# The gate product of a linear attention moves from GpSimd to VectorE, and the head norm is done pair by pair

### What is the reference?

```python
def _L1_attn_ref(x, Wq, Wk, Wv, Wu, Wo):       # 16 heads of 16 channels
    q, k, v, u = (x @ W, in heads, for W in (Wq, Wk, Wv, Wu))
    q = relu(q) / 4;  k = relu(k) / 4;  u = silu(u)
    kv  = einsum('bhlk,bhlv->bhkv', k, v)
    out = einsum('bhlk,bhkv->bhlv', q, kv)
    out = srms_norm(out) * u      # per token and head: out / sqrt(mean(out**2)), times the gate
    return out @ Wo
```

### What was edited?

ScalarE's copy of the attention output and GpSimd's product are gone; VectorE multiplies the attention output by the gate straight from PSUM (`times_u`). On VectorE the first pair's head norm and gate are complete before the second pair's sum begins, and the low part of the first turned pair (`output_lo(0)`) stands after the second pair's `times_u` and before the rest of its head norm.

```diff
 (ScalarE)
                 act.activation(sq[:, two, :], tiles_of((0, 2)[pair]), ACT.Square).then_inc(S["c_sq"], 1)
-                act.activation(obuf[:, two, :], tiles_of((0, 2)[pair]), ACT.Copy).then_inc(S["c_ocopied"], 1)

 (VectorE)
+            def times_u(pair):
+                two = slice(pair * PT, (pair + 1) * PT)
+                dve.wait_ge(S["c_sq"], pair + 1)
+                dve.wait_ge(S["c_ucopied"], pair + 1)
+                dve.tensor_tensor(obuf[:, two, :], tiles_of((0, 2)[pair]), us[:, two, :], ALU.mult) \
+                    .then_inc(S["c_ou"], 1)

             head_sum(0)
             head_rstd(0, 0)
+            times_u(0)
+            for k in range(1, HEAD_OPS):
+                head_rstd(0, k)
+            gate(0)
             head_sum(1)
             head_rstd(1, 0)
-            for pair in range(2):
-                for k in range(1, HEAD_OPS):
-                    head_rstd(pair, k)
-                gate(pair)
+            times_u(1)
             output_lo(0)
+            for k in range(1, HEAD_OPS):
+                head_rstd(1, k)
+            gate(1)

 (GpSimd)
-            for pair in range(2):
-                pool.wait_ge(S["c_ucopied"], pair + 1)
-                pool.wait_ge(S["c_ocopied"], pair + 1)
-                two = slice(pair * PT, (pair + 1) * PT)
-                pool.tensor_tensor(obuf[:, two, :], obuf[:, two, :], us[:, two, :], ALU.mult).then_inc(S["c_ou"], 1)
```

More of the change, by code:

```diff
@@ L241, in build_program @@
                  "wc_hi wc_lo c_q c_kv c_u c_qhi c_qlo c_kvhi c_kvlo c_ucopied c_state c_masked c_sthi c_stlo "
-                 "c_o c_sq c_ocopied c_ou c_hsum c_hrstd0 c_root c_hrstd1 c_gated o_turned o_hi o_lo wo_done "
+                 "c_o c_sq c_ou c_hsum c_hrstd0 c_root c_hrstd1 c_gated o_turned o_hi o_lo wo_done "
                  "w1_hi w1_lo w2_hi w2_lo sel_hi rt_hi rt_lo r_consts r_bias r_scores r_scored r_best r_found "
```

### What did one profiled run look like?

One profiled execution on the slowest core, in us unless ns is written; L12 is line 12 of the kernel. 1 busy time (PEld: TensorE's weight loads), 2 busy tenths in 40 slices (PEclk: granted clock), 3 DMA queues, 4 the chain that ended last, 5 costly groups with the idle time before them and its releaser, 6 DMA issues.

```text
span 277.7 us, 4034 instructions; the slowest of 8 cores (275.2 to 277.7 us)
## 1 busy us (share of the span) xinstructions
PE 258.8 (93%) x1439; PEld 215.1 (77%) x1439; DVE 179.7 (65%) x401; ACT 122.6 (44%) x214; POOL 95.4 (34%) x131
## 2 busy tenths in 40 slices
PE   6699797999999999999999999999989969999991
PEld 4588457888888888888888888988875639678890
DVE  4589886988989664257863433588437775523445
ACT  1489833465546434135242346534336314513412
POOL 3067457776687720014900035031003253000002
PEclk9689999999999999999999999999997999989998
DMA  6943300133330041000000480000000000000002
GB/s 150 253 114 114 113 0 2 59 113 105 84 98 0 2 144 45 2 0 0 0 2 0 148 286 2 0 2 0 2 0 0 0 1 2 0 0 2 0 0 76
DMA packets 8466, 13.35 MB, mean 48 GB/s; under 512 B 1376, under 2 KB 7536, under 8 KB 8192
## 3 DMA queue, kind: packets, MB, share of 16 engines
q1 hardware_dynamic: 8448, 13.11, 15.9%
HBM read 12.58 MB, written 0.52 MB: 47 GB/s over the span
## 4 chain that ended last, share of the span: by engine, by line
PE 79%; DVE 7%; ACT 4%; issue 4%; DMA 2%; POOL 2%; SPq 1%; DVEq 0%; POOLq 0%; ACTq 0%
PE ps L331 25%; PE ps L333 24%; PE ps L332 23%; PE ps L347 3%; DMA bq<-bqkv 2%; PE ps L341 2%; PE ps L574 2%; ACT qT L716 1%; DVE xn L878 1%; DVE xl L886 1%; DVE hsum L1139 1%; ACT xh L648 1%; POOL weight L1349 1%; DVE obuf L1158 1%; DVE ps L963 0%
## 5 line engine op out<-in xcount | busy, mean ns | idle before, releaser
L331 PE MATMUL ps<-xl,wfh 128*128 128x512 f32 (+1 forms) x136 | 52.6, 387 | 1.9 <-DVE xl L886 1.4
L333 PE MATMUL ps<-xh,wfl 128*128 128x512 f32 (+1 forms) x136 | 52.0, 382 | 0.0
L332 PE MATMUL ps<-xh,wfh 128*128 128x512 f32 (+1 forms) x136 | 51.7, 380 | 0.0
L735 ACT ACTIVATE hh<-hid 128x512 fp32r<-128x512 f32 x32 | 20.3, 633 | 48.6 <-DVE hid L1035 48.6
L1041 DVE TENSOR_TENSOR hl<-hid,hh 128x512 fp32r<-128x512 f32 x32 | 29.6, 926 | 15.5 <-ACT hh L735 15.5
L331 PE MATMUL ps<-wfl,hh 128*128 128x256 f32 x128 | 36.2, 283 | 0.0
L332 PE MATMUL ps<-wfh,hh 128*128 128x256 f32 x128 | 36.2, 283 | 0.0
L333 PE MATMUL ps<-wfh,hl 128*128 128x256 f32 x128 | 36.2, 283 | 0.0
L1349 POOL TENSOR_TENSOR weight<-code,sc 128x384 f32<-128x384 fp8e4 x32 | 32.1, 1025 | 9.2 <-DVE code L938 9.2
L1035 DVE TENSOR_TENSOR hid<-hid,ps 128x512 f32<-128x512 f32 x32 | 21.7, 678 | 20.0 <-PE ps L333 12.7
L1305 POOL TENSOR_SCALAR uvar<-umv 128x2 f32<-128x2 f32 x12 | 2.6, 217 | 84.3 <-DVE umv L901 47.0
(11 more groups left out here) (184 smaller groups left out, 568.0 us busy)
## 6 DMA issues: line engine op xcount, KB each, us to landing
pk<-packed SPq DMA_DIRECT2D x16, 192.0 KB, 2.5
sc<-scales SPq DMA_DIRECT2D x16, 192.0 KB
w1raw<-w SPq DMA_DIRECT2D x1, 1408.0 KB, 7.5
w2raw<-w SPq DMA_DIRECT2D x1, 1408.0 KB, 12.6
x<-x_in SPq DMA_DIRECT2D x4, 256.0 KB, 5.0
wcraw<-wl SPq DMA_DIRECT2D x1, 1024.0 KB, 6.4
waraw<-wqkv SPq DMA_DIRECT2D x3, 256.0 KB, 6.5
out<-x SPq DMA_DIRECT2D x2, 256.0 KB, 2.2
```

The source lines that it names most:

```text
L331: pe.matmul(dst, ah, bl, start=start and k == 0, stop=False, skip_group_check=not group_check)
L332: pe.matmul(dst, ah, bh, start=False, stop=False, skip_group_check=not group_check)
L333: last = pe.matmul(dst, al, bh, start=False, stop=stop and k == n - 1, skip_group_check=not group_check)
L735: act.activation(hh[n % SLOTS][:], hid[par][:], ACT.Copy).then_inc(S["hid_hi"], 1)
```

### What were the times without the change?

| | |
|---|---|
| median of 3 runs | 278.94 us (lowest 278.31) |
| profiled execution, own time | 279.86 us |
| its span, the slowest core (core 3) | 277.7 us (all cores 275.2 to 277.7) |
| PE busy | 258.8 us, 93% |
| DVE busy | 179.7 us, 65% |
| ACT busy | 122.6 us, 44% |
| POOL busy | 95.4 us, 34% |

### What did the forecast say?

The prediction took the order of small steps, a serial VectorE chain with ScalarE's roots, as the bound, not TensorE throughput. Second turn 2.6 us later plus 0.4 us clock risk gave 281.9 us, range 280.2 to 284.3.

### Faster or slower?

Change in run time: +1.8%.

The change makes the kernel slower: the ratio to the kernel before is 1.0183, 95% interval 1.0157 to 1.0209, about 5.1 us on 278.96; whether it is more than 2% the interval leaves open. Fast executions took 283.83 and 284.58 us; the median of all four, 287.49, also holds two that ran in the chip's slower state, which no comparison here uses. The profiled execution took 283.83 us, its slowest core (core 7) 281.8.

A forecast was written before the change was run, and what follows sets the result against it.

The forecast's parts named there:

- the clock: TensorE's granted clock: some 3 us more idle time, with the clock already dipping in this stretch; 0.4 us added for the risk.
- the chain of the second pair: Pair 1's sum, root, ScalarE copies, turned pair's copy, low part, remaining norm and gate: second turn 2.6 us later, 216.38 to 219.0.
- the first pair gains: Pair 0's head norm and gate on VectorE: gate ends at 213.05 instead of 214.66, 1.6 us earlier.
- The estimate of 0.2 us for the first tensor_scalar: First head-norm step on VectorE: 0.2 us unobstructed instead of 1.18, since a reciprocal of the same shape takes 0.34.
- nothing up to the next block absorbs the delay: Behind the second turn: output products and everything after wait for it in order, with no slack seen for its 2.6 us.
- The other side: ScalarE's copies and low part fit VectorE's waiting, turned pair 1.6 us earlier, pair 1 gate no later: time stays 278.5 us.

### Why was the prediction right in kind and short in size?

The forecast was 281.9 us, slower by some 3 us, between 280.2 and 284.3. The kernel became slower by 1.83%, about 5.1 us: the range just held it. The order of the steps was foreseen and sized well; the clock was sized too small.

**The main cause.** VectorE's new order puts the low part of the first turned pair ahead of the rest of the second pair's head norm, so the second gated output reaches TensorE 2.3 us later; TensorE is idle for 4.1 us ahead of the second turn (its transposition of that output), instead of 0.15, and the granted clock falls from 1.00 to 0.50 (2.4 to 1.2 GHz) for most of the output projection on seven of eight cores, which costs 1.8 us more on core 7, one of the two slowest. With both taken back (the low part behind the second gate, one more unused product of 0.86 us in the remaining gap) the kernel took 278.98 us, ratio 0.9992 to the kernel before. With the low part alone put back it took 281.70 (1.0073), with the idle time alone filled 282.99 (1.0131): neither alone takes the whole loss back.

**Right: the chain of the second pair.** The prediction followed it step by step: sum, root, two copies of ScalarE queued behind the root, the turned pair's copy, its low part, the rest of the norm, the gate. The trace has this order. It was sized 2.6 us and measured 2.27 (second turn at 9.51 us behind ScalarE's first square instead of 7.24). The sum added whole durations; the engine starts a step a little before the end of the one ahead (VectorE's reciprocal at 215.42, while the low part is drawn to 215.50).

**Right: the first pair gains.** Forecast 1.6 us earlier, measured 1.68 (3.90 instead of 5.58). The sum had two slips that did not show: its terms add up to 213.01, not 213.05, and it left out ScalarE's root of 0.22 us, which ran beside VectorE's new product. The estimate of 0.2 us for the first tensor_scalar without GpSimd's product beside it came out at 0.18, against 1.18 before. The Trainium skill, "SBUF — State Buffer", section "SBUF: two separate sides", says that VectorE, in a mode of two ports or with two inputs from SBUF, and GpSimd take a shared pair of ports as an exclusive lock, and that the one that comes later waits for the whole instruction; the trace agrees, since the 1.18 us ended 0.04 us behind GpSimd's product.

**Wrong in size: the clock.** The forecast saw some 3 us of idle time and added 0.4 us for the risk that it costs TensorE its clock; that is the term that was mis-sized. The dip that it read on the page before lay on core 3 alone, in unused products ahead of the first turn. After the change seven of eight cores fell in useful work: from the second turn to the next block's first turn they needed 1.1 to 2.3 us more than the 8.90 of before (10.71 on core 7, 1.81 more), while the one core whose clock was 1.00 there needed 8.90. That core's gap was shorter (2.67 us), but with 2.6 us more of unused products in the gap all eight cores kept 1.00 and needed 8.9. The proof apart from the order: with the kernel before left as it was and only TensorE's unused products around the first turn taken out, no turn moved, the clock stood at 0.50 between the turns on every core, the next block's first turn came 1.4 to 2.0 us later, and the time rose by 1.38%, 3.9 us. The Trainium skill, "TensorE: Matmul & The Clock Gate", section "What's actually happening", says that the slow clock is the default and activity releases it; the trace agrees at the gap (0.50 behind it, 1.00 again from 222 us), but the fall near 250 us, while TensorE is busy 2.00 of 2.00 us at 0.57, does not follow from that alone. The trace also shows that the loss falls on the useful work behind the gap.

**No term for the rest.** The 2.3 us of the order and the 1.8 of the output projection make 4.1 of the 5.1 us. The rest was in no term of the forecast. A second fall of the clock, below, fits it, but was not isolated: in the profiled execution the slowest cores without it ended at 280.4 and 280.7 us, the slowest with it at 281.8.

**Right: nothing up to the next block absorbs the delay.** With the clock held through the output projection, the next block's first turn came 2.3 us later (18.4 to 18.5 us behind the first square instead of 16.1).

**The other side did not happen.** The prediction's way to no loss was that ScalarE's copies and the low part would fit into VectorE's waiting. They did not: the copies wait for the second root, which waits for the second pair's sum, now behind the first gate, and VectorE stood idle 1.86 us for the turned pair's copy.

**Not the move of the product.** With the product on VectorE alone, and VectorE's order as before, the kernel took 278.37 us, ratio 0.9963 (0.9947 to 0.9979), slightly faster. With the new order alone, and the product left on GpSimd, it took 286.16 (1.0240), slower than the whole change. The move gives, the order takes.

**What stays open.** The clock falls a second time near 250 us, in the experts. Core 7 needed 53.88 us from the next block's first turn to the end instead of 51.81, and four of eight cores have this fall. It is no mark of the change: over the eight kernels traced, the clock between 245 and 255 us was below 1.00 on 14 of the 27 cores that had fallen in the output projection and on 14 of the 37 that had not, two of them in the kernel before (0.66 and 0.76 on the mean from 245 to 250). Yet it sets kernel times: with the low part alone put back, and with the unused products taken out, the cores that fell in the output projection alone ended at 277.3 us at most, no later than the slowest core of the kernel before (277.7), and those that fell twice at 279.6 to 281.7. What starts it was not tried; it would need the gaps between 222 and 250 us filled or opened one by one.

### What carries over to other kernels?

Ahead of an order change, follow the later half through every queue it passes, not only the engine that is reordered: here the first pair's gain of 1.7 us was worth nothing, since TensorE takes up the output projection only behind both turns. A gap on the matrix engine can have a second price, the slow clock on the work behind it, so move its filling work along with the gap. When a change has two parts, time each alone: one of them was a gain here.

### What did the runs show of the hardware that was not expected?

- With the low part put back, a gap of 1.55 us ahead of the second turn was followed, on four of the seven cores that had it, by a granted clock of 0.50 in the output projection; cut to 0.7 us by one more unused product, none of eight fell there. Its length alone does not decide. In the changed kernel with the idle time filled, three cores had a gap of 1.52 us at the same place, behind 3.60 us of unused products instead of 1.02, and stayed at 1.00. In the kernel before, seven cores had a gap of 1.65 us ahead of the first turn, with a turn and unused products behind it, and stayed at 1.00 in the output projection too.
- A fall that comes early, in unused work, can cost next to nothing: the one core of the changed kernel that fell to 0.50 there had its first turn 1.6 us later than the others (5.46 against 3.90), its second at 9.59 against 9.51, and the shortest span, 276.2 us against 278.7 to 281.8. With the low part put back and the gap filled, the core that fell there lost 0.65 us at the second turn (7.62 against 6.97) and 0.34 at the next block's. One core of the changed kernel had this fall, and five of the same kernel with only the idle time behind the first turn filled, though their programs are the same up to there.
- One program shows both clocks in one execution, core by core, and the kernel's time is that of its slowest core.
